# Attention kernel on one core: scores, maxima and values issued tile by tile instead of in pairs and batches of four

**Profile.** One profiled execution on the slowest core, in us unless ns is written; L12 is line 12 of the kernel. 1 busy time (PEld: TensorE's weight loads), 2 busy tenths in 40 slices (PEclk: granted clock), 3 DMA queues, 4 the chain that ended last, 5 costly groups with the idle time before them and its releaser, 6 DMA issues.

```text
span 507.5 us, 25236 instructions
## 1 busy us (share of the span) xinstructions
PE 460.7 (91%) x10756; PEld 302.6 (60%) x10756; DVE 385.8 (76%) x836; ACT 370.4 (73%) x794; POOL 186.8 (37%) x517
## 2 busy tenths in 40 slices
PE   5598888999999999999999998999999999999971
PEld 1356664666666656666666665666665666665650
DVE  4465687779788886887988888879798888888307
ACT  3176675778888767878787786777878878778863
POOL 6246774554867222172431212123525121111201
PEclk9589998999999999999999999999999999999996
DMA  4471111002212020020100101000100000000000
GB/s 138 142 184 51 49 50 49 23 16 80 56 39 70 25 49 3 3 50 3 50 26 3 49 5 46 7 3 4 49 4 5 23 3 3 4 3 3 4 3 21
DMA packets 10575, 17.73 MB, mean 35 GB/s; under 512 B 1488, under 2 KB 7008, under 8 KB 10464
## 3 DMA queue, kind: packets, MB, share of 16 engines
q1 hardware_dynamic: 9776, 15.10, 11.2%
q10 hardware_dynamic: 496, 0.51, 0.4%
q0 software_dynamic: 192, 0.52, 0.4%
HBM read 11.78 MB, written 4.19 MB: 31 GB/s over the span
## 4 chain that ended last, share of the span: by engine, by line
PE 73%; ACT 14%; issue 6%; DVE 3%; DMA 2%; ACTq 1%; SPq 1%; POOL 0%; DVEq 0%
PE o_bank L808 24%; PE t_bank L789 24%; PE s_all L772 19%; ACT probs L633 10%; ACT q_aug L650 2%; PE t_bank L825 2%; PE t_bank L743 2%; ACT sums L639 1%; PE t_bank L752 1%; DMA q2l_sb<-in_q2lT 1%; PE t_bank L844 1%; PE t_bank L833 1%; DMA k_aug<-k_parts_dram 1%; DVE tile_max L1005 0%; DMA k_parts_dram<-k_parts 0%
## 5 line engine op out<-in xcount | busy, mean ns | idle before, releaser
L633 ACT ACTIVATE probs<-t_bank 128x512 f32<-128x512 f32 (+3 forms) x640 | 305.2, 535 | 99.2 <-PE t_bank L789 95.5
L1005 DVE TENSOR_REDUCE tile_max<-s_all 128x2 f32<-128x1024 f32 x192 | 232.7, 1223 | 41.5 <-PE s_all L772 39.5
L789 PE MATMUL t_bank<-q_aug,k_aug 99*32 99x512 bf16 (+3 forms) x2560 | 230.2, 352 | 16.9 <-ACT q_aug L650 9.9
L772 PE MATMUL s_all<-k_aug,q_aug 72*32 72x512 bf16 (+3 forms) x2560 | 199.3, 351 | 7.4 <-DMA k_aug<-k_parts 3.6
L808 PE MATMUL o_bank<-probs,v_head 128*32 128x128 f32 x4352 | 168.8, 273 | 0.6 <-POOL probs L469 0.6
L808 PEld LDWEIGHTS o_bank<-probs,v_head 128*32 128x32 f32 x4352 | 142.9, 109 | 21.8 <-ACT probs L633 0.8
L789 PEld LDWEIGHTS t_bank<-q_aug,k_aug 99*32 99x32 bf16 x2560 | 91.0, 95 | 85.1 <-ACT probs L633 51.1
L1018 DVE CUSTOM_DVE_ANT_0 masked_scores<-s_all,mask 128x128 bf16<-128x128 f32 x192 | 86.4, 489 | 23.4 <-PE s_all L772 17.5
L772 PEld LDWEIGHTS s_all<-k_aug,q_aug 72*32 72x32 bf16 x2560 | 79.2, 97 | 38.3 <-issue 5.1
L469 POOL TENSOR_SCALAR_AFFINE_SELECT probs<-probs 128x512 f32<-128x512 f32 x64 | 40.8, 637 | 155.3 <-ACT probs L633 155.3
L1014 DVE TENSOR_REDUCE tile_max<-s_all 128x1 f32<-128x128 f32 (+1 forms) x64 | 28.7, 485 | 24.0 <-PE s_all L776 23.8
(11 more groups left out here) (113 smaller groups left out, 244.5 us busy)
## 6 DMA issues: line engine op xcount, KB each, us to landing
q_aug<-q_parts_dram SPq DMA_DIRECT2D x15, 288.0 KB
k_aug<-k_parts_dram SPq DMA_DIRECT2D x45, 96.0 KB
q_parts_dram<-q_parts SPq DMA_DIRECT2D x10, 128.0 KB, 3.1
k_parts_dram<-k_parts SPq DMA_DIRECT2D x9, 128.0 KB, 3.0
xT_sb<-in_xT SPq DMA_DIRECT2D x3, 256.0 KB, 3.3
out<-z SPq DMA_DIRECT2D x3, 256.0 KB, 2.4
xT_sb<-in_xT ACTq DMA_DIRECT2D x1, 256.0 KB, 3.4
q_parts_dram<-q_parts POOLq DMA_DIRECT2D x2, 128.0 KB, 2.5
```

The lines of the kernel that those rows point to most:

```text
L633: act.activation(probs[:, p + o:p + CW], t_bank[BANK_T[g] % T_RING][:, o:CW], ACT.Exp).then_inc(t_exped, 1)
L772: mm = pe.matmul(s_bank[i % S_RING][m:m + COL, 0:w], q_aug[0:ROWS, u % Q_RING, r * BT + m:r * BT + m + COL], keys, start=True, stop=c > 0)
L789: mm = pe.matmul(bank[m:m + COL, o:CW], k_aug[0:MAXED, j // BC, h, j % BC * BT + m:j % BC * BT + m + COL], q_aug[0:MAXED, u % Q_RING, o:CW ...
L1005: dve.tensor_reduce(tile_max[:, u % M_RING, r:r + 2, cc], scores, AX.X, ALU.max).then_inc(s_reduced, 1)
```

**Starting point.**

| | us |
|---|---|
| median of three runs | 509.16 (508.30 to 510.47) |
| the profiled execution, its own time | 509.21 |
| its span (first to last instruction) | 507.5 |
| PE busy | 460.7 (91%) |
| DVE busy | 385.8 (76%) |
| ACT busy | 370.4 (73%) |
| POOL busy | 186.8 (37%) |
| exponentials (ACT L633, 640) | 305.2, idle before them 99.2 |
| pair maxima (DVE L1005, 192) | 232.7, idle before them 41.5 |
| score tiles T (PE L789, 2560 matmuls) | 230.2 |
| maxima tiles S (PE L772, 2560 matmuls) | 199.3 |
| value tiles V (PE L808, 4352 records) | 168.8 |

**Reference program.**

```
Q = (x @ Wq.T) per head;  latent_k = x @ Wk_down.T;  latent_v = x @ Wv_down.T
q_lat  = einsum(Q, q_to_latent)
logits = einsum(q_lat, latent_k) / sqrt(64), causal
heads  = einsum(softmax(logits) @ latent_v, v_up);  attention = heads @ Wout.T
x = layernorm(x + attention)
x = layernorm(x + (quantised x) @ (quantised W).T + bias)
```

**Patch.** Four things change together. S no longer comes in pairs: each slot adds at most one S tile, and where the lead grows at a change of chunk it grows by one extra tile in every second slot until it has reached its new value. The pair reduction on VectorE now stands after the second tile of the pair. V no longer comes in batches: each slot takes one V tile, eight slots behind its T, with its own wait and its own increment of `p_used`. Where a new triplet begins, the first V tiles are held back two slots and then come two at a time, so that `copy_sums` has room. The ring of split maxima grows from 4 to 8 units. Three further edits give other names to the same places (`o_sums`, `TURN_ROW`, `COPY_MAX_AT`).

```diff
-    BATCH = BC
+    LAG = 8
+    VALUES_END = [F[u + 1] - 1 + LAG + (c == 0 and h % 3 == 0) for u, (c, h) in enumerate(UNITS)]
-    S_RING, T_RING, Q_RING, P_RING, M_RING = 4, 3, 12, 16, 4
+    S_RING, T_RING, Q_RING, P_RING, M_RING = 4, 3, 12, 16, 8
-    LAG = 6
...
-        S_UP_TO[g] = min(NT, max(S_UP_TO[g - 1], (g + 1 + LEAD[UNITS[UNIT_OF[g]][0]]) // 2 * 2))
+        S_UP_TO[g] = min(NT, max(S_UP_TO[g - 1], min(g + 1 + LEAD[UNITS[UNIT_OF[g]][0]], S_UP_TO[g - 1] + 1 + g % 2)))
...
-    PV_AT = {BATCH * n + BATCH - 1 + LAG: n for n in range(NT // BATCH)}
-    SUMS_AT = [F[u + 1] - 1 + LAG for u in LAST_UNIT]
+    VALUE_SLOT = [F[u] + LAG + (max(j, 2 + j // 2) if h % 3 == 0 else j) for u, (c, h) in enumerate(UNITS) for j in range(SIZE[u])]
+    SUMS_AT = [VALUES_END[u] for u in LAST_UNIT]
...
-                    act.wait_ge(p_used, (g - P_RING) // BATCH + 1)
+                    act.wait_ge(p_used, g - P_RING + 1)
...
-            def value_batch(n):
+            def value_tile(g):
...
-                pe.wait_ge(t_exped, (n + 1) * BATCH)
-                if last:
+                if j < BC * c:
+                    pe.wait_ge(t_exped, g + 1)
+                elif j == BC * c:
                     pe.wait_ge(masked, u + 1)
...
                 mm.then_inc(p_used, 1)
...
-                if g in PV_AT:
-                    value_batch(PV_AT[g])
+                for i in range(max(g - LAG - BC, 0), min(g + 1, NT)):
+                    if VALUE_SLOT[i] == g:
+                        value_tile(i)
...
-                    elif k % 2 == 0:
-                        reduce_pair(i)
+                    elif k % 2 == 1:
+                        reduce_pair(i - 1)
```

More of the change, by code:

```diff
@@ L30, in postln_block_kernel @@
     MAXED = MAX_ROW + PARTS
+    TURN_ROW = 96
     VW = 32
@@ L648, in copy_max @@
                 act.wait_ge(max_turned, u + 1)
-                rows = slice(MAX_ROW, MAXED)
-                act.activation(q_aug[rows, u % Q_RING, :], t_bank[BANK_M[u] % T_RING][rows, :], ACT.Copy).then_inc(max_copied, 1)
+                act.activation(q_aug[MAX_ROW:MAXED, u % Q_RING, :], t_bank[BANK_M[u] % T_RING][TURN_ROW:TURN_ROW + PARTS, :], ACT.Copy).then_inc(max_copied, 1)
             def copy_heads(c):
@@ L693, in _ @@
                     exp_tile(g)
-                if g in TURN_AT:
-                    copy_max(TURN_AT[g])
+                if g in COPY_MAX_AT:
+                    copy_max(COPY_MAX_AT[g])
                 if g in VALUES_AT:
@@ L791, in score_tile @@
                 mm.then_inc(t_ready, 1)
[L793 to L794 removed]
+            def value_tile(g):
+                u = UNIT_OF[g]
                 c, h = UNITS[u]
[L796 to L797 removed]
+                j, n = g - F[u], c * 6 + h // 3
+                if j == 0:
                     pe.wait_ge(v_ready, u + 1)
                     if h % 3 == 0:
[L800 to L802 removed]
+                        pe.wait_ge(sums_copied, n)
+                if j < BC * c:
+                    pe.wait_ge(t_exped, g + 1)
+                elif j == BC * c:
                     pe.wait_ge(masked, u + 1)
[L804 to L810 removed]
+                for q in range(max(j - BC * c, 0), BC):
+                    p = g % P_RING * CW + q * BT
+                    mm = pe.matmul(o_sums[q * VW:(q + 1) * VW, :], v_head[:, v_slot(h), j, :], probs[:, p:p + BT],
+                                   start=j == 0 and h % 3 == 0, stop=j == BC * c + q and (h % 3 == 2 or h == H - 1))
                 mm.then_inc(p_used, 1)
@@ L816, in turn_max @@
                 for r in range(BC):
-                    mm = pe.matmul(bank[MAX_ROW:MAXED, r * BT:(r + 1) * BT], max_parts[:, u % M_RING, r, 0:PARTS], ident_b[:],
-                                   start=True, stop=True)
+                    mm = pe.matmul(bank[TURN_ROW:TURN_ROW + PARTS, r * BT:(r + 1) * BT], max_parts[:, u % M_RING, r, 0:PARTS],
+                                   ident_b[:], start=True, stop=True)
                 mm.then_inc(max_turned, 1)
```

19 lines of the change are left out of this document (5 added, 14 removed).

**Estimate beforehand.** TensorE and ACT were taken to wait for each other around the three `t_bank`s, with DVE close to full too. Terms -6.4 -6.7 -4.6 -5.7 -2.7 -2.0 -3.0 = -31.1 from 509.2 give 478 us, range 467 to 498.

**After the run.** The edit saved 4.4% of the run time.

The changed kernel takes 486.76 us (median of four runs, 485.85 to 487.32) against 508.85 us (508.30 to 510.47) for the kernel before in runs beside it: a ratio of 0.956, with an interval of 0.953 to 0.959. It is faster by 22 us, where the prediction said 31. Direction and range held, and the time lies at the upper end of the forecast's own range (470 to 487); 9 of the 31 us did not come. The lines have moved with the edit: T is now L797, S L780, V L815, M L823, X L831, the exponential L642, `copy_max` L658, `copy_sums` L648, the pair reduction L1012, the negated maximum L1031.

What follows compares the result with a forecast made beforehand.

Steps and rivals of the forecast that it cites:

- chunk 0: Chunk 0's loop around `copy_max`: third T no longer behind a V batch, unit 3.19 to 2.74 us; 13 units, -5.7 us.
- plain units: Stalls of T in typical units go: -4.6 us in chunk 1, -6.7 in chunk 2, -6.4 in chunk 3.
- change 0 to 1: Change from chunk 0 to 1: extra S spread over twelve slots, less ACT idle, no half-clock stretch; -2.7 us.
- later changes: The two later changes of chunk: ACT idles less before exponentials for four extra S, about -1 each; -2.0 us.
- triplets (12): Triplet starts in chunks 1 to 3: X's .44 us loss goes, S waits about .19 for DVE; -3.0 us.
- The mechanism of T's banks: T wants its bank at 1.96 us (1.53 with M), past the 1.1 when it is free; stalls expected to go.
- Costs at nothing: V's own wait and increments, POOL's mask, changes of kind on TensorE and the deeper ring of maxima: each 0.
- The rival in which each change costs: TensorE pays for seven more changes of kind in four slots; at 50 ns each, 534 us; chance .06.
- A rival had the clock fall in chunk 0: TensorE's clock runs at .50 in chunk 0, total 509 us or more; slower or level; chance .04.
- What is late next: S waiting for DVE's pair reduction: .13 us a unit in chunks 1 and 3; M's copy, .08 in chunk 2.
- the first rival: DVE takes the wait over, S stops for its reductions: 499 us, or 489 if half is taken over; chance .20.
- A number of the list at the end: Among the signs of being right: ACT's idle before exponentials down by some 25 us.

Runs made afterwards that it cites:

- experiment 1: Kernel before with single S tiles, gradual lead and the deeper ring; V stays in batches of four, six slots behind: 496.59 us, ratio .977.
- experiment 2: Changed kernel with S back in pairs and its lead in one burst; V single, eight slots behind, deeper ring kept: 485.76 us, .955.
- experiment 3: Kernel before with V's lag raised from 6 to 8, V still in batches of four: 532.74 us, 1.048.
- experiment 4: Changed kernel with the nine weight-quantising steps spread, one in every fourth slot from slot 90 in chunk 1, instead of all in slot 40: 484.95 us, .954.
- experiment 12: Kernel of experiment 10 with the pair reduction reading only 256 of each tile's 512 keys, part of the maximum left out: 469.59 us, .924.
- experiment 5: Changed kernel with the pair reduction over only the first 256 of each tile's 512 keys, other maxima left out: 480.84 us, .946.
- experiment 6: Changed kernel with M and the copy of the maxima two slots earlier in chunk 2 alone: 483.79 us, .953.
- experiment 9: Changed kernel with ScalarE's copy of the sums one slot earlier: 485.19 us, .954.
- experiment 10: Kernel of experiment 8 (single S) with the copy of the sums one slot earlier: 480.41 us, .945.
- experiment 11: Kernel of experiment 7 (S in pairs) with the copy of the sums one slot earlier: 474.47 us, .933.
- experiment 7: Kernel of experiment 2 (S in pairs, single V) with maxima two slots earlier in chunk 2 and quantising steps spread over chunk 0's slots 24 to 56: 480.00 us, .944.
- experiment 8: Changed kernel (single S) with maxima two slots earlier in chunk 2 and quantising steps spread over chunk 0's slots 24 to 56: 480.66 us, .946.

**Why the prediction was right, and where it was wrong.**

The steps of the sum, as forecast and as the cuts of the two traces give them:

```
                                   forecast   measured   how measured
chunk 0                              -5.7       -2.4     55.6 to 53.2
plain units, chunk 1 (14)            -4.6       -2.7     5.21 to 5.02
plain units, chunk 2 (16)            -6.7       -4.3     7.90 to 7.63
plain units, chunk 3 (14)            -6.4       -5.6     10.59 to 10.19
change 0 to 1                        -2.7       -2.2     first two units, 15.76 to 13.53
later changes                        -2.0        -.8     first two units, less chunk 2's plain gain
triplets (12)                        -3.0       +1.9     beyond the plain gain: +.9, +1.9, -.9 in chunks 1, 2, 3
the other units                       0         -4.0     what is left
start and tail                        0         -1.8
sum                                 -31.1      -21.9
```

- **The mechanism of T's banks: right.** The weight load's wait for the exponential fell from 51.1 to 3.2 us, T comes every .66, and the loops are as long as worked out: 2.77 (2.74 forecast), 10.19 (10.13). Experiments 1 and 2 show that either edit alone removes most of this wait (22.5 and 4.0 us are left), and experiment 3 that V batches in a worse slot cost 24 us.
- **Costs at nothing: right for V's own increments and for the changes of kind.** T, S and V follow at .22. The rival in which each change costs has fallen. The rule of the Trainium skill (TensorE: Matmul & The Clock Gate, "The cost: per-tile semaphore tail") would have made it an estimated 12.6 us more. No run here shows that, with every tile's increment .22 us from the next; increments closer together were not tried. T, S and V are all 32 columns wide in the rows (99*32, 72*32, 128*32), so they say little on changes between wider forms. `mask_unit`, also put at 0, held V once, for .5 us.
- **Chunk 0: wrong by 3.3 us, in its cover.** The loop was right: without the late units (experiment 4) the thirteen units gain 6.0 us, where 5.7 were forecast. But the sum took the whole chunk as loop. The trace of before had VectorE's nine quantising steps, 3.1 us in a row, and I named only POOL. Their cover was four banks that happened to be free; either part of the change alone takes it away (late units of 5.09 us in experiment 1 and 6.14 in experiment 2). Experiment 4 measures the cost: 3.5 us, half-clock stretch included. A rival had the clock fall in chunk 0, and a piece of it came true, 3.4 us long. The advice of the Trainium skill (Perfetto Trace Analysis, "Matmul Optimizations") to keep matmuls back to back in batches is borne out only so far: the clock fell behind a hole of 2.14 us, but single tiles of three kinds in turn kept 1.00 from 69.6 us to 475.8, as the batches did before from 89.5 on.
- **What is late next: named, but too small in chunks 1 and 2.** S's wait for VectorE was charged at .13 a unit in chunks 1 and 3, .08 of copy in chunk 2. Units missed by .14, .15 and .06. Without VectorE's lateness and that of the copies the units are 4.84, 7.47 and 10.10 (experiment 12), so lateness costs .18, .16 and .09 in chunks 1, 2 and 3, where .13, .08 and .13 were charged. The rest of the miss is what the units take beyond the counted work of TensorE (4.78, 7.40 and 10.0), .06 to .10 us, and a slip: 4.78 and .13 make 4.91, not 4.88. In chunk 3 a pair's first bank is held longer when its S tiles come .66 apart (391.29, 391.95 above) than when they come .22 apart; that is how I explain why pairs wait 3.3 us and singles 23.0, and it is argued, not shown by itself. Of the first rival, VectorE takes the wait over, about 6 us came true: experiment 5. S waits 23 us for VectorE, which the prediction had listed as a sign of that rival.
- **Triplets: wrong in sign, by 4.9 us.** The step counted X's wait as gone and a little of VectorE's in its place. In chunk 2 the wait that decides is V's for `copy_sums`, a sign of being wrong that the prediction had listed but put at nothing. The kernel before does not have it: in one such unit its `copy_sums` ends at 261.66, and the first V comes at 263.11, right behind an S at 262.94. Now the slots in which V is held back are short, and V arrives too soon (252.43, experiment 6). In chunk 1 both that wait and VectorE's seem to lie there: the earlier copy shortens the triplet only when VectorE is not late (experiments 9 to 12). Even at the end 8.27 against 7.47 remains in chunk 2; what makes up these .8 us was not settled.
- **Changes of chunk.** At 0 to 1 the forecast was near (-2.2 for -2.7), and no stretch at .50 is left there; but experiment 2 has none either, with the burst of S. Six S tiles stand in a row in that burst, not eight as the prediction had it. The later ones brought .8 for 2.0: with the first pairs of units of chunk 3 still at 12.55 and 11.83, VectorE is the likely reason, as the first falls to 11.43 in experiment 5.
- **A number of the list at the end missed.** ACT's idle before exponentials was to fall by 25 and fell by 43 (99.2 to 56.2), and in experiment 2 by 28 (to 71.7) at the same total. It is no measure of this gain.
- **Luck in the total.** The steps that were forecast brought 16.1 of their 31.1 us. The other 5.8 of the 21.9 stand in the two rows that the prediction had at nothing: 1.8 at start and tail, which differ as much between kernels that open alike, and 4.0 in other units. Of these, 1.9 lie in the last two units of the chunks (9.12 to 8.05 for the last one of chunk 3), and the rest in units that were longer than plain ones before (7.31 to 5.78 and 6.30 to 5.35 in chunk 1). Why was not tried. That the time still lies within 470 to 487 is owed to these rows.

**What to carry to other kernels.**

Where engines pass banks round in a small ring, try issuing the kinds of work in turn: a batch can make its successor wait, and what it costs depends on where it happens to fall (+4.8% for moving the V batches by two slots). Which kinds should come singly is a question for each: V singly gave everything here, while S stayed better in pairs, with 3.3 us of waiting for VectorE instead of 23.0. Before counting a removed stall as gain, list everything on every engine that was hidden in it, one-off work too; then look for the second limit at the same height, since an edit that moves one of two equal limits shows nothing and may be worth 5 us once the other is gone (the same edit in experiments 10 and 11). And test the parts of a change singly: here the V part alone gave the whole gain, and with the mends of experiments 7 to 11 it came to 474.5 us, where the full change with the same mends came to 480.4.
